# Moving the rescaling of clamped values from VectorE to GpSimd in a block-quantised feed-forward

### What does this kernel compute?

```python
def _quantize_mx(x, ebits, mfrac, emax_elem, max_norm):
    xb = x.reshape(shp[:-1] + (shp[-1] // BLOCK, BLOCK))          # BLOCK = 32
    amax = jnp.max(jnp.abs(xb), axis=-1, keepdims=True)
    sexp = jnp.floor(jnp.log2(jnp.where(amax == 0, 1.0, amax))) - emax_elem
    scale = jnp.exp2(jnp.clip(sexp, -SCALE_EMAX, SCALE_EMAX))
    q = _quantize_elem(xb / scale, ebits, mfrac, max_norm) * scale
    return q.reshape(shp)
...
gate = _mx_linear(x, w_gate)
up = _mx_linear(x, w_up)
inter = jax.nn.silu(gate) * up
return _mx_linear(inter, w_down)
...
x = _layernorm(x + _L1_ffn_ref(x, L1_ffn_w_gate, L1_ffn_w_up, L1_ffn_w_down), axis=-1)
```

### What was edited?

The product of the clamped values with scale, for the chunks and for x, is made by GpSimd instead of VectorE. GpSimd makes it for a chunk just ahead of the division of the next chunk; that of x stands behind the product of chunk 1, ahead of the division of chunk 2. VectorE waits for it before it writes scale or the clamped values again.

```diff
--- before.py
+++ after.py
@@ -2169,7 +2169,7 @@
 
             STEPS = ("topped", "masked", "scaled", "inverted", "divided", "clamped")
             i_step, x_step = {k: sem(f"i_{k}") for k in STEPS}, {k: sem(f"x_{k}") for k in STEPS}
-            measured, averaged, idle = sem("measured"), sem("averaged"), sem("idle")
+            measured, averaged, idle, apart = sem("measured"), sem("averaged"), sem("idle"), sem("apart")
             block = ctx.enter_context(nc.Block())
             x_rows = x_in.rearrange("(n p) d -> n p d", p=P)
             y_rows = x_out.rearrange("(n p) d -> n p d", p=P)
@@ -2227,8 +2227,30 @@
                     nc.gpsimd.tensor_tensor(fine[:, a, :].rearrange("p (b e) -> p b e", e=MXB),
                                             src.rearrange("p (b e) -> p b e", e=MXB), wide, ALU.mult).then_inc(sems["divided"], 1)
 
-                def steps(n, u, twice_before=True, after=True):
+                def rescale(a, sems, s, dst, done):
+                    pool.wait_ge(sems["clamped"], s + 1)
+                    pool.sem_inc(apart, 1)
+                    wide = scale[:, a, :].rearrange("p (b o) -> p b o", o=1).to_broadcast([P, NB, MXB])
+                    nc.gpsimd.tensor_tensor(dst.rearrange("p (b e) -> p b e", e=MXB),
+                                            q8[:, a, :].rearrange("p (b e) -> p b e", e=MXB), wide, ALU.mult).then_inc(done, 1)
+
+                def rescale_chunk(n, j):
+                    wait(pool, i_copied, n * NJ + j - 1)
+                    rescale(j % 2, i_step, n * NJ + j, iq[:, j, :], i_quant)
+
+                def rescale_x(n):
+                    wait(pool, x_turned, n)
+                    rescale(2, x_step, n, xq[:, :], x_quant)
+
+                def steps(n, u, before=True, twice_before=True, after=True):
+
                     for j in range(NJ):
+                        if j:
+                            rescale_chunk(n, j - 1)
+                        elif before:
+                            rescale_chunk(n - 1, NJ - 1)
+                        if j == 2 and after:
+                            rescale_x(n + 1)
                         divide(inner[:, j % 2, :], j % 2, i_step, n * NJ + j)
                         if j == 0 and after:
                             divide(x_sb[:, 1 - u, :], 2, x_step, n + 1)
@@ -2239,14 +2261,17 @@
                     pool.wait_ge(var_ready, n + 1)
                     nc.gpsimd.tensor_tensor(rstd[:, :], veps[:, :], c.half[:, 0:1], ALU.pow).then_inc(rstd_ready, 1)
 
+                pool.sem_inc(x_quant, 2)
                 divide(x_sb[:, 0, :], 2, x_step, 0)
-                steps(0, 0, twice_before=False)
+                rescale_x(0)
+                steps(0, 0, before=False, twice_before=False)
                 steps(1, 1, twice_before=False)
                 with pool.Fori(1, N // 2 - 1) as i:
                     steps(i * 2, 0)
                     steps(i * 2 + 1, 1)
                 steps(N - 2, 0)
                 steps(N - 1, 1, after=False)
+                rescale_chunk(N - 1, NJ - 1)
                 root(N - 2)
                 root(N - 1)
 
@@ -2363,7 +2388,6 @@
             @block.vector
             def _(dve):
                 dve.sem_inc(summed, 2)
-                dve.sem_inc(x_quant, 2)
                 dve.sem_inc(inner_ready, 2)
 
 
@@ -2379,7 +2403,11 @@
 
                 def make_scale(a, sems, s):
 
-
+                    if a == 2:
+                        dve.wait_ge(x_quant, s + 2)
+                    else:
+                        wait(dve, i_quant, s - 1)
+                    dve.sem_inc(idle, 1)
                     dve.wait_ge(sems["masked"], s + 1)
                     nc.vector.tensor_scalar(scale[:, a, :], top[:, a, :], TINY, 16.0, ALU.max, ALU.mult).then_inc(sems["scaled"], 1)
 
@@ -2393,25 +2421,14 @@
                     nc.vector.tensor_scalar(q8[:, a, :], fine[:, a, :], 7.5 / 64, -7.5 / 64, ALU.min, ALU.max,
                                             saturate=False).then_inc(sems["clamped"], 1)
 
-                def rescale(a, sems, s, dst, done):
-                    dve.wait_ge(sems["clamped"], s + 1)
-                    dve.sem_inc(idle, 1)
-                    wide = scale[:, a, :].rearrange("p (b o) -> p b o", o=1).to_broadcast([P, NB, MXB])
-                    nc.vector.tensor_tensor(dst.rearrange("p (b e) -> p b e", e=MXB),
-                                            q8[:, a, :].rearrange("p (b e) -> p b e", e=MXB), wide, ALU.mult).then_inc(done, 1)
-
                 def clamp_chunk(n, j):
+
+                    wait(dve, i_quant, n * NJ + j - 1)
                     clamp(j % 2, i_step, n * NJ + j)
 
-                def rescale_chunk(n, j):
-                    wait(dve, i_copied, n * NJ + j - 1)
-                    dve.sem_inc(idle, 1)
-                    rescale(j % 2, i_step, n * NJ + j, iq[:, j, :], i_quant)
-
-                def rescale_x(n):
-                    wait(dve, x_turned, n)
-                    dve.sem_inc(idle, 1)
-                    rescale(2, x_step, n, xq[:, :], x_quant)
+                def clamp_x(n):
+                    dve.wait_ge(x_quant, n + 2)
+                    clamp(2, x_step, n)
 
                 def add_residual(n, i, u):
                     dve.wait_ge(res_in[u], i * 16 + 16)
@@ -2450,8 +2467,6 @@
                             clamp_chunk(*last)
                         dve.wait_ge(inner_ready, s + 3)
                         find_top(inner[:, j % 2, :], *chunk)
-                        if j or before:
-                            rescale_chunk(*last)
                         mask(*chunk)
                         if j == 3 and twice_after:
                             dve.wait_ge(x_in_sem[u], (i + 1) * 16 + 16)
@@ -2459,7 +2474,7 @@
                         if j == 0 and after:
                             invert(*x_next)
                         if j == 1 and after:
-                            clamp(*x_next)
+                            clamp_x(n + 1)
                         if j == 3 and twice_before:
                             normalise(n - 2)
                         make_scale(*chunk)
@@ -2467,8 +2482,6 @@
                             mask(*x_next_but_one)
                         if j == 1 and twice_before:
                             average(n - 2)
-                        if j == 1 and after:
-                            rescale_x(n + 1)
                         invert(*chunk)
                         if j == 3 and twice_after:
                             make_scale(*x_next_but_one)
@@ -2485,13 +2498,11 @@
                 mask(*x_first)
                 make_scale(*x_first)
                 invert(*x_first)
-                clamp(*x_first)
-                rescale_x(0)
+                clamp_x(0)
                 x_second = (2, x_step, 1)
                 dve.wait_ge(x_in_sem[1], 16)
                 find_top(x_sb[:, 1, :], *x_second)
                 mask(*x_second)
-                dve.wait_ge(x_quant, 3)
                 make_scale(*x_second)
                 steps(0, 0, 0, before=False, twice_before=False)
                 steps(1, 0, 1, twice_before=False)
@@ -2502,7 +2513,6 @@
                 steps(N - 1, N // 2 - 1, 1, after=False, twice_after=False)
                 clamp_chunk(N - 1, NJ - 1)
                 measure(N - 2)
-                rescale_chunk(N - 1, NJ - 1)
                 average(N - 2)
                 add_eps(N - 2)
                 normalise(N - 2)
```

### Where does the old version spend its time?

The page is one execution under the profiler, slowest core; times in us unless marked ns, Lnnn a source line. Parts: engine busy times, 40 slices in busy tenths (PEclk is TensorE's granted clock), DMA queues, the critical chain, the costliest instruction groups (busy, mean ns, idle before and its releaser), DMA issues. The chain is left out here.

```text
span 2561.0 us, 45928 instructions
## 1 busy us (share of the span) xinstructions
PE 2042.7 (80%) x14866; PEld 1655.1 (65%) x14867; DVE 1669.2 (65%) x3460; ACT 767.1 (30%) x2343; POOL 1212.9 (47%) x1596
## 2 busy tenths in 40 slices
PE   6999967776899999699988037878759999857776
PEld 5777746766789998688888025656448777533332
DVE  4666648995877767444343557777546676548897
ACT  3444422210411111122111014444335455423332
POOL 2444437985555555444340636555424554403333
PEclk9999969995999999899999568889779999889998
DMA  4222336552543333443332640110040111040111
GB/s 148 75 97 100 116 106 146 131 105 106 184 136 102 102 104 122 134 139 117 125 102 74 203 144 17 42 33 33 34 140 26 58 41 42 34 132 34 49 49 41
DMA packets 117087, 238.38 MB, mean 93 GB/s; under 512 B 12704, under 2 KB 33824, under 8 KB 114944
## 3 DMA queue, kind: packets, MB, share of 16 engines
q1 hardware_dynamic: 97920, 180.56, 21.0%
q0 software_dynamic: 9856, 39.85, 5.0%
q10 hardware_dynamic: 9216, 16.78, 3.2%
HBM read 160.97 MB, written 76.19 MB: 93 GB/s over the span
## 5 line engine op out<-in xcount | busy, mean ns | idle before, releaser
L92 PE MATMUL moes_gu_ps<-moes_xT_hi,moes_wu_hi 128*128 128x256 f32 x704 | 202.6, 288 | 8.4 <-DVE moes_wd_lo L1720 8.4
L93 PE MATMUL moes_gu_ps<-moes_xT_lo,moes_wu_hi 128*128 128x256 f32 x704 | 202.3, 287 | 0.0
L94 PE MATMUL moes_gu_ps<-moes_xT_hi,moes_wu_lo 128*128 128x256 f32 x704 | 202.0, 287 | 0.0
L418 POOL TENSOR_SCALAR cross_p_sb<-cross_p_sb,cross_rsum 128x256 f32<-128x256 f32 x256 | 120.0, 488 | 107.9 <-DVE cross_rsum L808 107.9
L92 PE MATMUL moee_gu_ps<-moee_xT_hi,moee_w_hi 128*128 128x256 f32 x504 | 146.7, 291 | 26.7 <-issue 26.7
L686 ACT ACTIVATE cross_p_sb<-cross_s_ps,cross_nmax 128x256 f32<-128x256 f32 x256 | 118.4, 488 | 155.5 <-DVE cross_nmax L802 155.5
L418 POOL TENSOR_SCALAR mha_p_sb<-mha_p_sb,mha_rsum 128x128 f32<-128x128 f32 (+1 forms) x256 | 104.6, 428 | 125.5 <-DVE mha_rsum L808 125.5
L418 POOL TENSOR_SCALAR gqa_p_sb<-gqa_p_sb,gqa_rsum 128x128 f32<-128x128 f32 (+1 forms) x256 | 118.9, 464 | 74.9 <-DVE gqa_rsum L808 56.4
L686 ACT ACTIVATE mha_p_sb<-mha_s_ps,mha_nmax 128x128 f32<-128x128 f32 (+1 forms) x256 | 104.7, 435 | 155.9 <-DVE mha_nmax L799 155.9
L2227 POOL TENSOR_TENSOR mxf_fine<-mxf_inner,mxf_inverse 128x512 f32<-128x512 f32 x64 | 67.0, 1047 | 174.4 <-DVE mxf_inverse L2388 174.4
L686 ACT ACTIVATE gqa_p_sb<-gqa_s_ps,gqa_nmax 128x128 f32<-128x128 f32 (+1 forms) x256 | 104.7, 435 | 143.6 <-DVE gqa_nmax L799 143.6
(11 more groups left out here) (474 smaller groups left out, 6960.5 us busy)
## 6 DMA issues: line engine op xcount, KB each, us to landing
moee_wraw<-in_moe_experts POOLq DMA_DIRECT2D x24, 768.0 KB, 4.9
sorted_x<-mha_zeros SPq DMA_DIRECT2D x16, 1024.0 KB, 7.7
moes_mx_w<-in_mx_weights SPq DMA_DIRECT2D x48, 256.0 KB, 2.8
moee_x_sb<-sorted_x SPq DMA_DIRECT2D x22, 512.0 KB, 3.9
sorted_y<-moee_o_sb SPq DMA_DIRECT2D x21, 512.0 KB, 3.0
moes_stage<-in_moe_shared SPq DMA_DIRECT2D x11, 768.0 KB, 4.4
convb_strip_hi<-strips ACTq DMA_DIRECT2D x32, 256.0 KB, 3.6
convb_strip_lo<-strips ACTq DMA_DIRECT2D x32, 256.0 KB, 4.1
```

The costliest lines, as they stand in the source:

```text
L92: nc.tensor.matmul(out, lhs[0], rhs[0], start=first, stop=False)
L93: nc.tensor.matmul(out, lhs[0], rhs[1], start=False, stop=False)
L94: return nc.tensor.matmul(out, lhs[1], rhs[0], start=False, stop=last)
L418: last = nc.gpsimd.tensor_scalar(x, x, rsum[:, g % 2, h, tt:tt + 1], out_scale, ALU.mult, ALU.mult)
```

### What were the times without the change?

| | |
|---|---|
| Time, median of 3 runs | 2569.11 us (2563.74 to 2571.26) |
| The profiled execution: time, span | 2562.77 us, 2561.0 us |
| VectorE, TensorE, ScalarE, GpSimd busy, whole span | 65%, 80%, 30%, 47% |
| 2380 to 2420 us (in the feed-forward), busy us of 40 | VectorE 35.91, TensorE 30.20, ScalarE 12.37, GpSimd 13.71 |
| Granted TensorE clock there | 1.00 |

### What was expected?

VectorE's queue was taken to set the feed-forward's pace, 16.36 us per tile; -0.39 - 0.60 + 0.66 = -0.33 us per tile, times 16 tiles about -5 us, gave 2565 us, range 2540 to 2583.

### Did it help?

Run time stayed within half a per cent, up by 0.3%.

The changed kernel takes 2575.08 us (median of 17 runs), the kernel before, timed with it, 2569.39 us: a ratio of 1.003, 95% interval 1.0017 to 1.0043. It is 0.3% slower. That lies inside the range of the forecast (2540 to 2583 us), but the central figure of 2565 us and its sign missed. One of the 17 runs took 4734 us, in a slow state, and stays out of the ratio.

What follows compares the result with a forecast made beforehand.

Steps and rivals of the forecast that it cites:

- the central figure of 2565 us and its sign: Whole kernel: predicted 2565 us, a gain of about 5 us; chances faster 0.40, same 0.36, slower 0.24.
- GpSimd needs about what a division costs for the product: On GpSimd in the feed-forward: each moved product should cost what a division costs, 1.05 us.
- The guard against a slower product: On GpSimd: 1.3 us for the product from 8-bit values would lose 1.25 us per tile, giving about 2584 us.
- The mask waits for the end of GpSimd's product: On VectorE: the mask of the maxima is held until GpSimd's product ends, 1.4 us behind the clamp's start.
- A gain of 0.13 us in each of three chunks: VectorE's queue: mask at 1.4 instead of 1.53 us behind the clamp's start, together -0.39 us per tile.
- 0.60 us more in the chunk that rescaled x: VectorE's queue: in the chunk that rescaled x, another 0.60 us goes, a gain.
- A loss of 0.66 us in the third chunk: Two GpSimd products ahead of the division hold scale to about 2.4 us; next clamp at 4.13 instead of 3.47 us.
- The sum for VectorE, -0.33 us per tile: Feed-forward: -0.39 - 0.60 + 0.66 = -0.33 us per tile, times 16 tiles about -5 us.
- The other way for the time to fall out on the slow side: GpSimd needing 1.3 us for the product from 8-bit values, giving about 2584 us; chance of slower 0.24.
- The fast rival: VectorE's small operations are not held: about 1.5 us per tile kept, about 2544 us; chance of faster 0.40.

### Why was the prediction wrong?

The main cause of the measured 0.3% more: the product of x, the next tile's input, comes late from GpSimd. TensorE idles 3.3 to 4.8 us for it instead of 1.83 us, and in many tiles its granted clock falls to one half. Where the low clock lasts 6.8 us, gate and up take 3.3 instead of 1.9 us and start late too, and the next tile's first product on VectorE waits 1.05 us for them: such tiles take 17.68 us, the undisturbed ones 16.46 us. The gain that could have paid for this was gone already, above all because GpSimd's products hold two small operations on VectorE, the mask (which keeps the exponent of the maxima) and the scale made from it. With TensorE kept busy by 52 extra transposes in that wait, the clock was 0.96 to 1.00 in windows of 40 us, the feed-forward took 281.6 instead of 288.3 us, and the whole kernel 2571.6 us, 1.0006 of the time before. With the product of x back on VectorE and those of the chunks still on GpSimd it took 2565.14 us, 0.9984.

- **GpSimd needs about what a division costs for the product (forecast 1.05 us): right.** Measured 1045 ns, in the 8-bit form too. The guard against a slower product (1.3 us, giving 2584 us) was not needed.
- **The mask waits for the end of GpSimd's product: right in kind.** The mask went from 167 to 536 ns on average and, in the timeline, ended 0.04 us after the product. The Trainium skill has such a rule ("SBUF — State Buffer", section "Who interferes with whom"): a VectorE operation in a mode that uses both ports, which tensor_scalar can enter, is blocked for the whole of a GpSimd instruction that began first. The trace agrees with that rule, even for operations of 16 elements per partition. Leaving mask and scale out saved 1.01 us per tile in the kernel before and 2.1 us in the changed one, so 1.1 us of what the hold takes would come back without it.
- **A gain of 0.13 us in each of three chunks (mask at 1.4 us behind the clamp's start instead of 1.53 us): wrong, the term that was mis-sized.** By the forecast's own terms a product of 1.05 us right behind a clamp of 0.43 us ends at 1.48 us, which leaves 0.05 us. Measured, the product starts 0.60 us behind the clamp's start, and the mask ended 1.68 us behind it (1.70 us before). The fourth chunk came out at 4.44 us (4.39 us before), the first at 3.44 us (3.47 us). With the chunks' products alone on GpSimd the third chunk took 3.43 instead of 3.47 us. So a chunk gains 0.04 us or nothing.
- **0.60 us more in the chunk that rescaled x: about right.** From the first chunk's clamp to the second's it was 5.03 us before and 4.35 us after, 0.68 us less, where the forecast had 0.73 us with the 0.13 us of the step before.
- **A loss of 0.66 us in the third chunk, where two products stand ahead of the division: right in kind, 0.1 us small.** It took 4.23 us instead of 3.47 us.
- **The sum for VectorE, -0.33 us per tile: wrong in sign, by small sizes.** A tile in which nothing else interferes took 16.46 us instead of 16.37 us, +0.09 us. Over 16 tiles that is +1.4 us, not -5 us. The four errors, 0.18, 0.10, 0.05 and 0.10 us in the fourth to the third chunk, all go the same way.
- **The step that was missing: what the later x does on TensorE.** The prediction counted VectorE's queue alone, since it sets the pace, and put TensorE, busy for three quarters, at nothing. But TensorE also takes its work in order and waited 1.83 us for x already. On average of 11 tiles the changed kernel took 16.89 us, 0.43 us above its undisturbed tile, about 7 us over 16 tiles, where VectorE's own 0.09 us per tile make 1.4 us. That the fall of the clock, not the lateness alone, makes the wait is shown by the 52 extra transposes: with x as late as ever but the clock kept up, no tile took 17.6 us. That the fall costs much only with so late an x is shown the other way round: with the product of x put ahead of the second chunk's, the clock fell as well (0.88 to 0.96 in windows of 40 us), once for 6.7 us, but no later product waited for gate and up, tiles took 16.2 to 16.3 us (16.53 us behind the long fall), and the kernel took 2568.24 us, 0.9994.
- **The other way for the time to fall out on the slow side** was named as a slow GpSimd, with about 2584 us. The time did come out slower than before, but by another mechanism. The fast rival (nothing is held, 1.5 us per tile kept, 2544 us) is ruled out by the mask's 536 ns.

The long tiles of 17.68 us are those behind 6.8 us at the low clock, and those of 16.50 to 16.77 us stand behind about 3.4 us. Why the long stretches come every second time, and only ahead of the seventh tile and after, is not settled. The late x isn't the only thing that lets the clock fall either: with the product of x on VectorE it fell twice behind waits of no more than 1.8 us, at no cost.

### What carries over to other kernels?

Work moved from VectorE to GpSimd is worth only what GpSimd's time beside it does not hold up: look which VectorE operations will then fall under the GpSimd instruction, and count the tiny ones on the chain, because they wait as long as the large ones. Then follow the moved result to its reader on every other engine. TensorE at three quarters busy isn't free if its idle time is gathered into one stretch ahead of a single transposition, because the clock that it can lose there slows the work behind it, and that costs time once the work has nothing in hand. Here the product of x was the part to leave where it was (2565.14 us) or at least to put first on GpSimd (2568.24 us); the rest of the move neither gained nor lost much.

### What did the runs show of the hardware?

- Two VectorE operations on 16 elements per partition, 0.17 us alone, took 0.62 and 0.97 us under GpSimd products of 1.05 us, and ended 0.04 us after them. Maxima (0.68 us) kept their time under the same products, and in the changed kernel without mask and scale so did a reciprocal (0.25 us) and a product with an operand in PSUM (0.63 us).
- Between two GpSimd products back to back, a waiting VectorE operation gets its turn: the mask ended at 2424.41 although the second product had started at 2424.33 us. The scale, ready just after, waited for the whole second one.
- TensorE's granted clock fell to one half in the wait for x or just behind it, for about 3.4 us behind waits of 3.3 to 4.3 us and for about 6.8 us at waits of 4.8 us in the changed kernel, and stayed at 1.00 in other tiles of it with waits of 3.4 us. Where 52 transposes of 3.07 us in all stood in the wait, it fell twice in 11 tiles, for 3.4 us; 24 transposes (1.50 us) were not enough to keep it up. It also fell twice for 3.4 us in the kernel with the product of x on VectorE, where the waits for x around it were 1.8 us. How long the wait is does not settle it alone: with the product of x put first on GpSimd, waits of 3.96 and 3.97 us came with 3.5 and with 6.7 us at one half. The Trainium skill has the clock depend on how busy TensorE has been ("TensorE: Matmul & The Clock Gate", section "What's actually happening"); the two fillings agree with that.
